# 88 idle bf16 products in place of 54 in the filling and emptying stages of a decoder kernel

### Which function is being tuned?

```python
def reference(x, ctx, weight, Wq, bq, ..., w2, b2):
    y = x.reshape(b, t, 16, 8).transpose(0, 2, 1, 3)
    attn = softmax(einsum('bhtk,bhsk->bhts', y, y) / sqrt(8))
    o = einsum('bhts,bsc->bhtc', attn, x)          # every head takes all of x
    x = layernorm(x + concat(o) @ weight)
    x = layernorm(x + cross_attention(x, ctx, ctx, window=64))
    z = x
    for l in range(2):                             # local attention, gated MLP
        z = z + local_attention(shift(z) @ wqkv[l]) @ wo[l]
        a, g = split(layernorm(shift(z)) * ln_g[l] + ln_b[l]) @ w1[l] + b1[l]
        z = z + (a * gelu(g)) @ w2[l] + b2[l]
    return layernorm(x + z)
```

### Which lines change?

The filling string gets 18 idle products in place of 11: the row of 11 becomes 14, and two rows of two are new, each between two steps of the first local layer. The emptying string gets 70 in place of 43: rows of 7, 6, 12, 7 and 2 become 9, 9, 17, 10 and 4, and five rows of two or three are new. All other letters keep their order. The wait of the idle products in the filling stage now names how many samples' values must have been read out of the bank (1 for the first 14, then 2, then 3), and the first 21 in the emptying stage, in place of 7, wait for one sample less.

```diff
--- before.py
+++ after.py
@@ -50,7 +50,8 @@
 HELD = 0
 SKEW = {"S": 1, "Z": 1, "C": 2, "A": 3, "D": 3, "M": 3, "O": 4, "B": 4, "E": 4, "N": 5, "P": 5}
 Z_LAG = tuple(STEP * (SKEW[letter] - SKEW["S"]) for letter in "AB")
-EARLY_GAPS = 7
+FIRST_GAPS = (1,) * 14 + (2,) * 2 + (3,) * 2
+EARLY_GAPS = 21
 SETS = ((0, 3), (3, 3), (6, 3), (9, 3), (12, 3), (15, 1))
 SET_UP = (2, 2, 2, 2, 2, 6)
 
@@ -72,12 +73,13 @@
 
 
 ORDER_TENSOR = (
-    ("SZSZSZSSSZSSSSSSSSWWWWWWWWWWWSCCZSZCCSZCCSZCSCSCCSCSCCSSCSSCSCLSAASCAACSZZZSCCAZSASSCCDDCSSCCCSSCCCSSDCDSCDCSD"
-     "MAAMAOOCAOCSBZBSCZBSCABSASSZZDCSSCDBBSCSCCCEECCCSSDDSCDCSDCEMEEMAOEONAAONSBPPBAPBZZSCBCSAZASZSSCCDDBBCSSCEECSS"
-     "CCCDSSDCCDCSDSCEEMCECME"),
+    ("SZSZSZSSSZSSSSSSSSWWWWWWWWWWWWWWSCCZSZCCSZCCSZCSCSCCSCSCCSSCSSCSCLSAWWASCAACSZZZSCCAZSASSCCDDCSSCCCSSCCCSSDCDS"
+     "CDCSDMAWWAMAOOCAOCSBZBSCZBSCABSASSZZDCSSCDBBSCSCCCEECCCSSDDSCDCSDCEMEEMAOEONAAONSBPPBAPBZZSCBCSAZASZSSCCDDBBCS"
+     "SCEECSSCCCDSSDCCDCSDSCEEMCECME"),
     ("ONAOAONABPSPBABPZSCZBSACAZSDSCSDCZSSCCBBSSCEECCCSDDSSDCCCSDEEMCCECME"),
     ("ONAOAONASPBPABSBPZZSCBACSZSSCCAZSCSCDDBCBSSCCEECSDCCCDSSCCDECSEDEMAEAMNOOAAONBPPBBPAACBCDCDCBBCCECECCCDCCCDCCD"
-     "CEDEMAEAMEOOAAOBNBAABDDBWWWWWWWBNBDEEDPDDEMEPMEOOEPOBNBWWWNBPBPWWWWWWBBWWEEWWWWWWWWWWWWPEEWWEWWENWWWWWWWNPPWWP"))
+     "CEDEMAEAMEOOAAOBNBAABDDBWWWWWWWWWBWWNBWWWDWWEEDPDWWWDEMWWEPMEOOEPOBNBWWWNBPBPWWWWWWWWWBBWWEEWWWWWWWWWWWWWWWWWP"
+     "EEWWEWWENWWWWWWWWWWNPPWWWWP"))
 ORDER_VECTOR = (
     ("SSSSSSSSSSSSSSSSSSSCCCSSCCSSCCLSSSSCSSSCSSCCSCLSSSSSAAAAACSCSCASSCCCCDDDSDSSDSDSSSCSCSSCSCSDMCMMSMSASAOAOCCCAA"
      "SSBBSSBBBCACCCDSDDSBSDODEESDSSSEESSECSCSESDCMMMSCMSCENNNONAOAAPABBABSPSSBBSSCCCABCCDDDPCCDEEDESOSDSSESSSEESSSD"
@@ -847,7 +849,7 @@
                 for n in range(steps):
                     if first == 0:
                         pe.wait_ge(made_first, 2)
-                        pe.wait_ge(SELF.z_ready, STEP)
+                        pe.wait_ge(SELF.z_ready, STEP * FIRST_GAPS[n])
                         spare = LOC[1].b1
                     else:
                         pe.wait_ge(LOC[0].resid, STEP * (B - 1 if n < EARLY_GAPS else B))
```

### What did one profiled run look like?

One profiled execution on the slowest core, in us unless ns is written; L12 is line 12 of the kernel. 1 busy time (PEld: TensorE's weight loads), 2 busy tenths in 40 slices (PEclk: granted clock), 3 DMA queues, 4 the chain that ended last, 5 costly groups with the idle time before them and its releaser, 6 DMA issues. The chain is left out here.

```text
span 1363.4 us, 41792 instructions
## 1 busy us (share of the span) xinstructions
PE 1298.9 (95%) x13550; PEld 906.1 (66%) x13550; DVE 1069.0 (78%) x3190; ACT 979.1 (72%) x2688; POOL 761.7 (56%) x843
## 2 busy tenths in 40 slices
PE   5999999999999999999999999999999999999876
PEld 2566666777766677766667777666777666776653
DVE  3667888888888888888888888888888888888743
ACT  2357777777787777778777777777777777777753
POOL 1135666555666555566655566565556666555653
PEclk9799999999999999999999999999999999999989
DMA  5000000000000000000000000000000000000000
GB/s 168 11 5 2 6 8 7 6 2 6 6 6 4 6 6 2 6 6 6 4 6 6 2 6 6 4 6 6 6 2 6 6 4 6 6 3 4 6 1 6
DMA packets 21042, 12.44 MB, mean 9 GB/s; under 512 B 4700, under 2 KB 19846, under 8 KB 20998
## 3 DMA queue, kind: packets, MB, share of 16 engines
q1 hardware_dynamic: 18790, 8.04, 2.2%
q10 hardware_dynamic: 2208, 3.84, 0.8%
HBM read 9.78 MB, written 2.10 MB: 9 GB/s over the span
## 5 line engine op out<-in xcount | busy, mean ns | idle before, releaser
L1292 POOL TENSOR_TENSOR local_rn<-local_sc,half_neg 128x8 f32<-128x8 f32 x128 | 211.0, 1649 | 69.3 <-DVE local_sc L1143 69.3
L1313 POOL TENSOR_TENSOR local_e<-local_e,local_rd 128x512 f32<-128x512 f32 x128 | 133.3, 1041 | 197.2 <-DVE local_rd L1160 197.2
L954 ACT ACTIVATE local_e<-local_ps,local_bias,local_rn 128x128 f32<-128x128 f32 x512 | 229.4, 468 | 13.2 <-DVE local_bias L1156 13.1
L668 PE MATMUL self_ps<-self_z,self_e 128*128 128x129 f32 x1024 | 146.0, 285 | 2.4 <-ACT self_e L881 1.1
L690 PE MATMUL local_ps<-wz,self_kT 128*128 128x512 f32 x256 | 138.2, 625 | 5.9 <-ACT self_kT L887 5.7
L1075 DVE SCALAR_TENSOR_TENSOR self_y<-self_ps,self_rd,self_y 128x128 f32<-128x128 f32 x448 | 133.1, 345 | 9.5
L668 PEld LDWEIGHTS self_ps<-self_z,self_e 128*128 128x128 f32 x1024 | 127.4, 192 | 11.6 <-DVE self_y L1075 2.3
L1296 POOL TENSOR_TENSOR local_cosp<-local_cosp,local_sinp 128x512 f32<-128x512 f32 x64 | 81.4, 1272 | 87.1 <-DVE local_sinp L1135 87.0
L1151 DVE TENSOR_REDUCE local_m<-local_ps 128x4 f32<-128x512 f32 x128 | 87.9, 687 | 39.0 <-PE local_ps L589 38.2
L934 ACT ACTIVATE local_sq<-local_ps 128x512 f32<-128x512 f32 x128 | 76.0, 594 | 48.4 <-PE local_ps L750 43.6
L954 ACT ACTIVATION_READ_ACCUMULATOR local_e<-local_ps,local_bias,local_rn 128x1 f32 x512 | 109.8, 215 | 0.0
(11 more groups left out here) (179 smaller groups left out, 3322.8 us busy)
## 6 DMA issues: line engine op xcount, KB each, us to landing
self_xin<-x SPq DMA_DIRECT2D x32, 64.0 KB, 1.8
cross_cin<-ctx_in SPq DMA_DIRECT2D x32, 64.0 KB, 1.8
out<-local_out SPq DMA_DIRECT2D x32, 64.0 KB, 1.6
wqkv_s<-wqkv ACTq DMA_DIRECT2D x2, 768.0 KB, 9.7
wz<-w_heads ACTq DMA_DIRECT2D x4, 256.0 KB, 5.9
w_r<-w ACTq DMA_DIRECT2D x2, 341.0 KB, 11.0
con<-consts SPq DMA_DIRECT2D x1, 640.0 KB, 6.7
wo_s<-wo ACTq DMA_DIRECT2D x2, 256.0 KB, 10.8
```

Source lines behind the costliest of these rows:

```text
L668: last = nc.tensor.matmul(bank[:, 129 * j:129 * j + 129], s.e[:, h0 + j, :], s.z[:, h0 + j, :], start=True, stop=True)
L954: nc.scalar.activation(s.e[:, a, p, :], bank[:, 128 * p:128 * p + 128], ACT.Exp, bias=s.bias[:, a, p:p + 1], scale=s.rq[:, a, p:p + 1], ac ...
L1292: nc.gpsimd.tensor_tensor(s.rn[:, heads], s.sc[:, heads], half_neg[:, 0:LH], ALU.pow).then_inc(done, STEP)
L1313: nc.gpsimd.tensor_tensor(s.e[:, a, :, :], s.e[:, a, :, :], s.rd[:, a, :].unsqueeze(2).to_broadcast([128, LH // 2, 128]), ALU.mult)\
```

### How fast was the old version?

| what | value |
|---|---|
| median of 3 runs | 1370.85 us (1366.49 to 1371.11) |
| profiled execution, its own time | 1365.17 us |
| span in the profile | 1363.4 us |
| TensorE products (PE) busy | 1298.9 us, 95% |
| VectorE busy | 1069.0 us, 78% |
| ScalarE busy | 979.1 us, 72% |
| GpSimd busy | 761.7 us, 56% |
| mean granted TensorE clock | 0.991 |
| idle products seen, 28.8 to 31.3 us | 11, 379 ns each |
| idle products seen, 1303.8 to 1357.1 us | 43, 379 ns median |

### What did the forecast say?

TensorE, busy 95% of the span, was taken to bound the kernel. From 1370.85 us, half of 5.1 us less 0.2 us of cost, about 2.4 us, came off: 1368.4 us, range 1363.5 to 1373.0 us.

### Did it help?

New time over old: 0.9972, so close to no change.

| what | before | after |
|---|---|---|
| median (lowest to highest) | 1366.50 us (1362.16 to 1371.11), 22 runs | 1362.48 us (1360.07 to 1367.01), 22 runs |
| ratio after / before | | 0.9972, 95% interval [0.9961, 0.9983] |
| profiled execution, its own time | 1365.17 us | 1361.17 us |
| span in the profile | 1363.4 us | 1359.4 us |
| mean granted clock over the 22 runs after | | 0.9955 |

The change takes off 0.28%, about 4 us. The 22 runs of the kernel before include the three that were shown ahead of the prediction; their median of 1370.85 us lay 4.35 us above that of all 22.

A forecast was written before the change was run, and what follows sets the result against it.

The forecast's parts named there:

- The starting point: Whole kernel: the time before the change from which the gain was subtracted, 1370.85 us, the median of three runs.
- The gain: Filling and emptying stages: half of the 5.1 us lost to a lowered clock, less 0.2 us cost, about 2.4 us.
- three falls: Clock at 0.83 in 30 to 40, 90 to 100 and 1310 to 1320 us, about 1.7 us lost in each.
- No cost: Filling and emptying stages: 34 more products, 7.5 us of TensorE, nearly all inside existing waits; 0 to 0.5 us of cost.
- Out of reach: Losses the change could not recover: 2.6 us between 60 and 70 us, 1.3 us between 1290 and 1300 us.
- The way to slower: Longer rows overrun waits shortened by the higher clock; half of 7.5 us lands on the path, nothing gained: 1374.6 us.

### Why the time fell by 4 us, and where the prediction failed

The main cause: with the 512 columns of the added idle products TensorE's granted clock spent less time at 1.2 GHz in the filling and emptying stages: in the two traces one fall fewer before the second sample, none between the second sample and the third (at 93 us), and one fewer in the emptying stage. Counting for each stretch its length times what its clock lacks to 1.00, the loss before the last output product went from 11.96 to 6.82 us, and 4.0 of these 5.1 us came off the time. Over all executions the mean granted clock rose from 0.991 to 0.9955. With the same 34 instructions in the same places but 4 columns each, the clock was 0.9910 and the time 0.9996 [0.998, 1.0013] of that before; with no idle products at all (the 54 of the kernel before left out too) the clock was 0.979 and the time 1.0038 [1.0015, 1.006] of it. The trace of the full change finds its 4.0 us as 1.8 us up to the second sample (at 87 us), 1.3 us up to the third, 1.2 us in the emptying stage, and 0.4 us lost in the loop.

The direction and the mechanism were as forecast, though not fall by fall: the median went from 1366.50 to 1362.48 us, and the forecast was a small gain from the clock, 2.4 us, called smaller than the spread of the times. The predicted 1368.4 us (1363.5 to 1373.0) was nevertheless 5.9 us too high and its range did not hold the time. Step by step:

- **The starting point: failed, and the largest part of the miss.** The prediction subtracted its gain from 1370.85 us, the median of three runs, two of which were near 1371 us. Over 22 runs the kernel before has a median of 1366.50 us. That is 4.35 of the 5.9 us. The third run (1366.49 us) and the profiled execution (1365.17 us) pointed there, and the prediction did not use them.
- **The gain: mis-sized.** It was taken as half of the 5.1 us that three falls had cost, because falls may come back later and waits may eat the rest. Measured were 4.0 us. The count of falls was too short (it left out one at 48 us), yet 5.1 us is also what the clock gave back in the two traces. The caution had a ground: in the trace with only the filling stage changed, the fall at 34 us went and the one behind it, at 45 us, was twice as long. Little was eaten by waits: the loop carried the lead of the filling stage (3.13 us) through 1120 us and lost 0.37 us of it. Priced by the way between equal steps, the fall at 93 us was worth 1.3 us of the 1.7 us that its clock reading gives, and the one near 1311 us 1.2 to 1.4 us of 1.7 us. Some three quarters (4.0 of 5.1 us), not half, would have been the better share here.
- **No cost: right.** 34 products are 7.5 us of TensorE, and no row held up real work by an amount that can be seen. The wait behind the first row went from 1.08 to 0.43 us, the one that had been the longest in the emptying stage from 1.73 to 0.65 us. Only behind two new rows, the two products near 59 us and the three at 1305.7 us, does the next product follow without a wait; behind the second, TensorE was back in a wait of 0.59 us by 1308 us. The row near 59 us, issued at half clock in a 0.81 us wait, cost nothing: the lead was 1.81 us at 54 us and 1.82 us at 87 us.
- **Out of reach: right in sum.** These were the falls from 58 us and at 1297 us, which the prediction did not expect the change to remove. The first begins at 56 us now and is as long as before. The fall at 1297 us, ahead of every row of the emptying stage, moved to 1278 us and cost about as much there. Nothing in the change acts between these places, so this one moved without a cause that the traces show. The Trainium skill, "TensorE: Matmul & The Clock Gate", section "What's actually happening", says that the monitor behind the clock looks at activity in a rhythm of its own that does not restart with the kernel, so that the same program sees its transitions at other points from run to run. This case's traces agree: with the same 11 idle products in the filling stage the clock from 30 to 88 us was 0.88 in the kernel before and 0.85 in the one with only the emptying stage changed, and with the same 18 the fall that begins at 46 us with the full change began at 45 us and was twice as long with the filling stage changed alone.
- **The way to slower: did not come.** It had longer rows overrunning shortened waits; each of the six lengthened rows still ended before the next step was ready, with 0.26 to 0.73 us left.

One part is less sure than the others: the 1.8 us before the second sample. Among four kernels with whole added products there the time to that point is 86.4 to 87.4 us, among four without 88.0 to 90.2 us, one trace each, so the direction is clear and the size is not. Nor is it shown what the three products of the first row gave and what the two near 59 us gave, as no run parted them; with 4 columns in their place the clock from 30 to 40 us was 1.00 too, and the fall came at 45 us. And the gains of the two stages alone were not resolved by their timed runs (ratios 1.0 [0.9983, 1.0017] for the filling stage and 0.9994 [0.9978, 1.0011] for the emptying stage), only by the way between equal steps and by the mean clock (0.9922 each, against 0.9909 and 0.9955).

### What carries over to other kernels?

Where an in-order TensorE waits in short pieces and its granted clock falls, idle products that fit inside those waits can keep it up; in this kernel about three quarters of what the clock's reading gave for a fall came off the time. Look for the stretches with a clock below 1.00, check that a wait long enough stands there (0.22 us for each product of 512 columns), and count on little where TensorE has slack anyway: without any idle products the clock from 1336 to 1363 us was 0.56, 11.9 us by its reading, and the whole emptying stage took only 5.1 us longer. When effects are a few us in a thousand, compare starts of the same step in the traces rather than the totals, in more than two traces (two with the same filling string were 1.6 us apart at the second sample), and take the starting point from many runs or from a median that the profiled execution confirms.

### What was not expected of the hardware?

- The clock fell here with no long pause ahead of it. Before the fall at 1311 us the longest single wait of TensorE was 0.92 us; it was busy in the records for 4.82 of 8.00 us, in pieces. The change brought this to 7.01 us and the clock stayed up. A single longer wait was not followed by a fall: the kernel before waited 1.73 us ahead of its product at 1344.8 us and next fell at 1362 us. The kernel before, then the kernel after:

```profile
1304.00:1312.00 8.00, 4.82 (x34) 3.16 (x34) 3.88 (x11) 7.14 (x22) 6.47 (x6) 0.94 0.00 0
```

```profile
1304.00:1312.00 8.00, 7.01 (x82) 4.76 (x82) 3.03 (x9) 6.12 (x23) 4.31 (x4) 1.00 0.00 1
```

- Executions of one kernel at one mean clock fall into two groups some 5 us apart. Of ten runs of the kernel before at a clock of 0.990, seven took 1365.56 to 1366.22 us and three 1370.94 to 1371.04 us. The mean clock does not part them, the step is larger than the effect studied here, and what it is stays open: only one trace per kernel was kept. It would account for a poor starting point from three runs, and for single stages that time did not resolve; with the filling stage changed alone, 5 of 12 runs took 1367.5 to 1369.0 us and the others 1362.5 to 1364.7 us.
